# Attention B with transposed keys and values, own step tables for its first and last turn, and the second FFN begun inside the last turn

## Chip, core and metric

The kernel runs on one core of one Trainium2 chip, in one launch. The metric is the device time of that launch in microseconds (us). A core has five engines that run their own instruction queues and meet through semaphores: PE (TensorE, matrix products and transposes into the eight banks of PSUM), DVE (VectorE), ACT (ScalarE), POOL (GpSimd, which works on SBUF only here) and SP (SyncE, which here issues the loads and stores).

## What is computed

The input `x` has 2 batches of 512 rows with 512 channels, all float32. Four residual blocks follow each other:

```python
x = x + attn_a(layernorm(x), ...)     # one head of 128
x = x + ffn(layernorm(x), ...)        # inner width 1376, result truncated to int8
x = x + attn_b(layernorm(x), ...)     # 32 query heads, 8 key/value heads of 128
x = x + ffn(layernorm(x), ...)        # the same weights again
```

Attention B is

```python
q = hidden @ wq.T; k = hidden @ wk.T; v = hidden @ wv.T
q = q * cos + rotate_half(q) * sin;  k = k * cos + rotate_half(k) * sin
scores = q @ k.T / sqrt(128)          # scaled by key, causal mask, 4 query heads share a key head
out = (softmax(scores) @ v) @ wo.T
```

Each exact float32 product is made of three products in the fp32r format: every operand is split into a rounded part `hi` and the rest `lo`, and PE adds hi*lo, lo*hi and hi*hi.

## The kernel before

`build` places all tiles by hand and writes one instruction stream per engine. The stages are attention A, FFN 0, attention B, FFN 1.

Attention B runs 16 turns, `u = 2 * g + b`: key head `g` from 0 to 7, batch `b` 0 or 1. In a turn PE makes, for that head and batch, scores `s` (block `k` of 128 queries, head `h`; 16 pieces of three products), transposes of the probabilities `t` (10 groups of four), probability times value `pv` (10 pieces of three products), output projection `y` (4 pieces of 12 products), and beside it the keys, values and queries of the next turn: `kv` (4 pieces), `kt` (four transposes of the rotated keys) and `q` (four heads in two halves of six products). The order is written out by hand, one table per engine (`PE_UNIT`, `POOL_UNIT`, `ACT_UNIT`, `DVE_UNIT`, from line 320), with entries (step, turn offset, argument). `walk` runs a start-up table (`PE_FIRST` and its like), then group 0, a loop over groups 1 to 6, group 7, and `LAST_TURN`, a short list that all engines share. `unit_order` leaves steps out of the same unit table in the first turn (nothing of a turn before) and in the last one (no next turn), so their steps keep the places that they have in the middle. Layer norm steps `ln` of FFN 1 for tiles of 128 rows (a: statistics, b: centre, t: PE transposes, c: split into hi and lo) and the first weight split of FFN 1 (`gu`) stand in the unit tables too, and run in the last turn alone.

Keys and values: `kv` in PE's `run` multiplies a token block as the stationary operand with the 256 columns of key and value weights, 12 products of 256 columns per block, two blocks to a bank (banks 0 and 1). So keys and values arrive with tokens on the partitions. `kv_out` on ACT takes `v_hi` off the bank (L780), on DVE it rotates the keys with `tab_k` and makes `v_lo` (L1023 to L1028), once for each half. POOL adds the two rotation products (L597), PE transposes the keys into bank 2 (`kt`, L1335), and ACT and DVE split them into `k1` and `k2` (L785, L786, L1032 to L1040). Query heads use banks 0, 1, 2, 1 in this order and wait for what was in them: head 0 and 1 for `v_done`, head 2 for `k_done`. Scores use banks 3 and 4 in turn, and a score waits until DVE has taken the minimum of the one two before. On DVE, the minimum of a score (L1072) stands behind the reciprocal of the sum of the score before (L1096), which waits for ACT's exponential (L800).

FFN 1 starts with `chunk(0, 0)`: gate and up of batch 0, with the transposes of the last layer norm tile between the products of up, then batch 1. Its first gate and up come after all of attention B.

## Time and profile before

| | us |
|---|---|
| time, median of 3 runs | 1186.34 (1185.94 to 1186.40) |
| time of the profiled execution | 1185.11 |
| its span, first to last instruction | 1183.3 |
| PE busy in the span | 1152.6 (97%), 6030 matmuls |
| DVE busy | 847.8 (72%) |
| ACT busy | 650.4 (55%) |
| POOL busy | 456.3 (39%) |

The span lies 1.8 us under its own execution's time. Busy of PE is the union of its matmuls' durations. A matmul of 512 columns lasts 389 to 393 ns in the records while the next one starts some 0.23 us after it, so a break shorter than the difference can't be seen as idle time: it shows in the distances between starts.

### The profile page before, as it was taken

Reading aid. Unit: us, or ns where it says so; the run is one execution under the profiler, and the core shown is the slowest. Engines: PE = TensorE matmul, PEld = TensorE weight load, DVE = VectorE, ACT = ScalarE, POOL = GpSimd, SP = SyncE. Lnnn points to the kernel's source line nnn. Section 1 sums busy time; section 2 is a strip of 40 time slices with the busy share of each in tenths; the row PEclk is TensorE's granted clock in tenths of the full one; section 3 lists DMA queues with packets and bytes.
Section 4 is the critical chain, followed back from the end, with each engine's and each line's share of the span. In section 5 each row is a group of like instructions: output and inputs, shape, how many; then the busy total and the mean of one; then the engine's idle time right before and its main releaser. Section 6 shows DMA issues by size and latency. Waiting matters only on the chain.

```text
span 1183.3 us, 19535 instructions
## 1 busy us (share of the span) xinstructions
PE 1152.6 (97%) x6030; PEld 970.3 (82%) x6030; DVE 847.8 (72%) x2062; ACT 650.4 (55%) x1493; POOL 456.3 (39%) x378
## 2 busy tenths in 40 slices
PE   7889999989999999999999999999999999999998
PEld 6767888777888888888888888888888877788886
DVE  6668876987667676676766866767667688677655
ACT  3633442337666666665855765766666577443421
POOL 3515543554333432522622532344343150245422
PEclk8999999999999999999999999999999999999999
DMA  5102211101101100200200100110010020022101
GB/s 191 45 27 66 68 62 45 45 10 37 45 11 36 46 10 9 70 9 0 62 27 0 44 35 9 35 44 9 24 56 9 1 63 1 27 81 67 48 18 54
DMA packets 24810, 45.76 MB, mean 39 GB/s; under 512 B 2880, under 2 KB 3136, under 8 KB 24768
## 3 DMA queue, kind: packets, MB, share of 16 engines
q1 hardware_dynamic: 23904, 43.92, 12.3%
q10 hardware_dynamic: 864, 1.31, 0.3%
q8 instruction: 23, 0.38, 0.1%
q14 instruction: 19, 0.16, 0.0%
HBM read 43.12 MB, written 2.10 MB: 38 GB/s over the span
## 4 chain that ended last, share of the span: by engine, by line
PE 89%; DVE 7%; POOL 1%; issue 1%; ACT 1%; DMA 0%; POOLq 0%; DVEq 0%; ACTq 0%
PE bank L1115 18%; PE bank L1117 17%; PE bank L1116 17%; PE bank L1123 16%; PE bank L1126 8%; PE bank L1359 6%; PE bank L1273 2%; PE bank L1272 2%; DVE xn_tmp L857 1%; PE bank L1135 1%; PE bank L1335 1%; DVE stats L851 1%; DVE xn_lo L863 1%; POOL rstd L545 1%; DVE f_off L926 0%
## 5 line engine op out<-in xcount | busy, mean ns | idle before, releaser
L602 POOL TENSOR_TENSOR rq_cos<-rq_cos,rq_sin 128x512 f32<-128x512 f32 x64 | 82.6, 1291 | 377.3 <-DVE rq_sin L1051 377.3
L800 ACT ACTIVATE prob<-prob,nmax 128x128 f32<-128x128 f32 (+3 forms) x256 | 143.1, 559 | 87.3 <-DVE nmax L1072 86.6
L752 ACT ACTIVATE prob<-prob,rec 128x128 f32<-128x128 f32 (+3 forms) x256 | 140.9, 556 | 12.2 <-DVE rec L1096 12.1
L557 POOL TENSOR_TENSOR f_val<-f_val,f_sgn 128x512 f32<-128x512 f32 x59 | 76.2, 1292 | 179.5 <-DVE f_val L931 179.5
L1115 PE MATMUL bank<-xn_hi,wgu_lo 128*128 128x512 f32 x352 | 137.6, 391 | 2.0 <-DVE f_z L914 0.9
L1117 PE MATMUL bank<-xn_hi,wgu_hi 128*128 128x512 f32 x352 | 137.0, 389 | 0.0
L1116 PE MATMUL bank<-xn_lo,wgu_hi 128*128 128x512 f32 x352 | 137.0, 389 | 0.0
L1080 DVE TENSOR_TENSOR pt_lo<-bank,pt_hi 128x512 fp32r<-128x512 f32 x160 | 110.1, 689 | 17.8 <-ACT pt_hi L809 12.7
L809 ACT ACTIVATE pt_hi<-bank 128x512 fp32r<-128x512 f32 x160 | 93.1, 592 | 48.7 <-PE bank L1359 48.6
L1115 PE MATMUL bank<-xn_hi,wq_lo 128*128 128x512 f32 x256 | 102.8, 401 | 1.9 <-DVE v_lo L1028 1.9
L1072 DVE CUSTOM_DVE_ANT_0 prob<-bank,tab_m 128x256 f32<-128x256 f32 (+2 forms) x192 | 104.3, 543 | 0.0
L1117 PE MATMUL bank<-xn_hi,wq_hi 128*128 128x512 f32 x256 | 100.7, 393 | 0.0
L1116 PE MATMUL bank<-xn_lo,wq_hi 128*128 128x512 f32 x256 | 100.5, 393 | 0.0
L1123 PE MATMUL bank<-wo_lo,o_hi 128*128 128x512 f32 x256 | 100.2, 391 | 0.0
L1123 PE MATMUL bank<-wo_hi,o_hi 128*128 128x512 f32 x256 | 100.0, 391 | 0.0
L608 POOL TENSOR_TENSOR qT_lo<-rq_cos,qT_hi 128x512 fp32r<-128x512 f32 x64 | 83.3, 1301 | 30.5 <-ACT qT_hi L790 30.5
L1359 PE MATMUL bank<-ident,prob 128*128 128x128 f32 x640 | 93.8, 273 | 0.8 <-ACT prob L752 0.8
L1115 PE MATMUL bank<-k_hi,qT_lo 128*128 128x256 f32 (+2 forms) x256 | 88.6, 346 | 1.8 <-DVE nmax L1072 1.8
L710 ACT ACTIVATE f_abs<-f_z 128x512 f32<-128x512 f32 x44 | 27.8, 632 | 113.6 <-DVE f_z L914 111.9
L1090 DVE TENSOR_TENSOR x<-bank,x 128x512 f32<-128x512 f32 x64 | 44.3, 691 | 63.3 <-PE bank L1126 62.7
L1359 PEld LDWEIGHTS bank<-ident,prob 128*128 128x128 f32 x640 | 77.1, 140 | 11.2 <-ACT prob L752 1.5
L1096 DVE RECIPROCAL rec<-esum 128x1 f32<-128x1 f32 x256 | 41.0, 160 | 63.1 <-ACT prob L800 42.4
(146 smaller groups left out, 3106.1 us busy)
## 6 DMA issues: line engine op xcount, KB each, us to landing
raw<-weights SPq DMA_DIRECT2D x149, 256.0 KB, 2.7
out<-x SPq DMA_DIRECT2D x7, 256.0 KB, 2.0
x<-x ACTq DMA_DIRECT2D x4, 256.0 KB, 6.0
x<-x SPq DMA_DIRECT2D x4, 256.0 KB, 6.0
tab_q<-rope_q SPq DMA_DIRECT2D x1, 512.0 KB, 3.8
tab_k<-rope_k SPq DMA_DIRECT2D x1, 512.0 KB, 4.6
tab_m<-masks SPq DMA_DIRECT2D x1, 384.0 KB, 5.1
raw<-weights ACTq DMA_DIRECT2D x1, 256.0 KB, 6.8
```

Of the source, the lines that this page charges most:

```text
L608: pool.tensor_tensor(qT_lo[:, b, h, :], rq_cos[:, h % 2, :], qT_hi[:, b, h, :].bitcast(F32), ALU.subtract).then_inc(q_lo, 1)
L752: act.activation(prob[k % 2][:, h, 0:w], prob[k % 2][:, h, 0:w], ACT.Copy, scale=rec[:, k, h:h + 1]).then_inc(norm_done, 1)
L800: act.activation(prob[k % 2][:, h, 0:w], prob[k % 2][:, h, 0:w], ACT.Exp, bias=nmax[:, k, h:h + 1], scale=-1.0, accum_out=esum[:, k, h:h + ...
L809: act.activation(pt_hi[:, par, :], bank[5 + par][:], ACT.Copy).then_inc(pth_done, 1)
L1072: dve.tensor_tensor_reduce(p_out, src, causal[:, 512 - w:512], -SCALE, -LOWEST, ALU.add, ALU.min, nmax[:, k, h:h + 1]).then_inc(min_done, 1)
L1080: dve.tensor_tensor(pt_lo[:, par, :], bank[5 + par][:], pt_hi[:, par, :].bitcast(F32), ALU.subtract).then_inc(ptl_done, 1)
L1115: pe.matmul(out_ap, s_lo, m_hi, start=start and i == 0, stop=False)
L1116: pe.matmul(out_ap, s_hi, m_lo, start=False, stop=False)
L1117: r = pe.matmul(out_ap, s_hi, m_hi, start=False, stop=stop and i == n - 1)
L1123: pe.matmul(out_ap, a, b, start=start and i == 0, stop=False)
L1126: r = pe.matmul(out_ap, a, b, start=False, stop=stop and i == len(lo_terms) - 1)
L1359: r = pe.transpose(bank[5 + par][:, P * h:P * h + P], prob[k % 2][:, h, P * kt:P * kt + P], ident[:])
```

## The change

Four things are changed, and all tables of attention B are written anew.

1. `kv` swaps its operands: the weights of keys or of values are stationary, the 512 tokens of a batch stream. A piece is six products of 512 columns; two pieces make the transposed keys in bank 0, two the transposed values in bank 1. The keys need no transposes any more: DVE rotates them as it does the queries, with `tab_q` (`tab_k` and its load of 512 KB are gone), POOL adds, and ACT and DVE split them, now out of SBUF. The values are copied to SBUF by ACT (new tile `vT`), transposed by PE into bank 2 (`vt`) and split there by ACT and DVE.
2. The first turn gets own tables (`*_ZERO`, and a new `*_FIRST`), the last one too (`*_LAST`, with `LAST_TURN` in it). The layer norm steps leave the unit tables.
3. In the last turn PE makes gate and up of FFN 1 for chunk 0 and chunk 1 of batch 0, and chunk 0 of batch 1; FFN 1's own code skips these.
4. In the last turn `y` 1 goes to bank 2, since bank 1 is used by layer norm and by up.

```diff
 PE, kv:
-                    tok = slice(SEQ * b + P * t, SEQ * b + P * t + P)
-                    r = product(bank[t // 2][:, 2 * P * (t % 2):2 * P * (t % 2) + 2 * P],
-                                [(xn_hi[:, c, tok], xn_lo[:, c, tok], wkv_hi[:, c, :], wkv_lo[:, c, :])
-                                 for c in range(CK)])
+                    cols = slice(SEQ * b, SEQ * b + SEQ)
+                    r = product(bank[t // 2][:],
+                                [(wkv_hi[:, t // 2, c, :], wkv_lo[:, t // 2, c, :], xn_hi[:, c, cols],
+                                  xn_lo[:, c, cols]) for c in (2 * (t % 2), 2 * (t % 2) + 1)],
+                                start=t % 2 == 0, stop=t % 2 == 1)
 PE, q:
-                        elif h < 2:
-                            pe.wait_ge(v_done, 2 * u + h + 1)
-                        elif h == 2:
-                            pe.wait_ge(k_done, u + 1)
+                        elif h < 3:
+                            pe.wait_ge((k_rot, vT_done, v_done)[h], u + 1)
 PE, kt becomes vt:
-                    pe.wait_ge(kv_rope, u + 1)
+                    pe.wait_ge(vT_done, u + 1)
...
-                        r = pe.transpose(bank[2][:, P * t:P * t + P], rk_cos[:, t, :], ident[:])
+                        r = pe.transpose(bank[2][:, P * t:P * t + P], vT[:, P * t:P * t + P], ident[:])
 PE, new step gu:
+                    fb, i, j = arg
+                    pe.wait_ge(lo_done, lo_f[1] + 2 * i + 2)
+                    if i:
+                        pe.wait_ge(f_zd, NB * NI + 1)
+                    else:
+                        pe.wait_ge(ln_lo, 3 * NT + TB * (fb + 1))
+                        if fb == 0:
+                            pe.wait_ge(*((y_res, TB * u + 1) if j == 0 else (vT_done, u + 1)))
+                    gate_up(fb, j, i, i, bank[2 * fb + j][:], (f_gate, f_up)[j])
 ACT:
+                elif what == "vT":
+                    act.wait_ge(kv_done, 2 * u + 2)
+                    need(act, vt_done, u)
+                    act.activation(vT[:], bank[1][:], ACT.Copy).then_inc(vT_done, 1)
...
+                    act.activation(v_hi[:, b].rearrange("p t d -> p (t d)"), bank[2][:], ACT.Copy)\
+                       .then_inc(vh_done, 1)
 DVE:
+                elif what == "k_rot":
+                    dve.wait_ge(kv_done, 2 * u + 1)
+                    need(dve, kh_done, u)
...
+                    dve.tensor_tensor(rk_cos, bank[0][:], tab_q[:, 0, :], ALU.mult)
+                    dve.tensor_tensor(rk_sin[0:half, :], bank[0][half:P, :], tab_q[half:P, 1, :], ALU.mult)
+                    dve.tensor_tensor(rk_sin[half:P, :], bank[0][0:half, :], tab_q[0:half, 1, :], ALU.mult)\
+                       .then_inc(k_rot, 1)
+                elif what == "v":
+                    dve.tensor_tensor(v_lo[:, b].rearrange("p t d -> p (t d)"), bank[2][:],
...
-                    dve.tensor_tensor(k2_tmp[:], bank[2][:, 0:P], colscale, ALU.mult).then_inc(k2_scaled, 1)
-                    dve.tensor_tensor(k1_lo[:, b, 0:P], bank[2][:, 0:P], k1_hi[:, b, 0:P].bitcast(F32),
+                    dve.tensor_tensor(k2_tmp[:], rk_cos[:, 0:P], colscale, ALU.mult).then_inc(k2_scaled, 1)
+                    dve.tensor_tensor(k1_lo[:, b, 0:P], rk_cos[:, 0:P], k1_hi[:, b, 0:P].bitcast(F32),
...
-                    dve.tensor_tensor(k2_lo[:, b, P:SEQ], bank[2][:, P:SEQ],
+                    dve.tensor_tensor(k2_lo[:, b, P:SEQ], rk_cos[:, P:SEQ],
 PE's tables:
+        PE_FIRST = [
+            ("q", 0, (0, 0)), ("ln", 0, ("t", 2, 5)), ("q", 0, (0, 1)), ("kv", 0, 0), ("q", 0, (1, 0)),
+            ("q", 0, (1, 1)), ("q", 0, (2, 0)), ("kv", 0, 1), ("ln", 0, ("t", 2, 6)), ("ln", 0, ("t", 2, 7)),
+            ("q", 0, (2, 1)), ("q", 0, (3, 0)), ("kv", 0, 2), ("kv", 0, 3), ("q", 0, (3, 1)), ("vt", 0, 0),
+        ]
+        PE_ZERO = [
+            ("kv", 1, 0), ("s", 0, (0, 0)), ("s", 0, (0, 1)), ("kv", 1, 1), ("kv", 1, 2), ("s", 0, (0, 2)),
+            ("s", 0, (0, 3)), ("s", 0, (1, 0)), ("kv", 1, 3), ("q", 1, (0, 0)), ("s", 0, (1, 1)),
+            ("s", 0, (1, 2)), ("t", 0, (0, 0)), ("q", 1, (0, 1)), ("pv", 0, (0, 0)), ("s", 0, (1, 3)),
+            ("s", 0, (2, 0)), ("q", 1, (1, 0)), ("vt", 1, 0), ("q", 1, (1, 1)), ("s", 0, (2, 1)),
...
+        PE_LAST = [
+            ("s", 0, (0, 0)), ("pv", -1, (2, 2)), ("s", 0, (0, 1)), ("s", 0, (0, 2)), ("t", -1, (3, 0)),
...
+            ("y", 0, 1), ("s", 0, (3, 1)), ("gu", 0, (0, 0, 0)), ("t", 0, (2, 0)), ("s", 0, (3, 2)),
+            ("t", 0, (2, 1)), ("s", 0, (3, 3)), ("pv", 0, (2, 0)), ("gu", 0, (0, 0, 1)), ("t", 0, (2, 2)),
+            ("pv", 0, (2, 1)), ("ln", 0, ("t", 3, 4)), ("pv", 0, (2, 2)), ("t", 0, (3, 0)), ("t", 0, (3, 1)),
+            ("y", 0, 2), ("pv", 0, (3, 0)), ("t", 0, (3, 2)), ("pv", 0, (3, 1)), ("ln", 0, ("t", 3, 5)),
+            ("t", 0, (3, 3)), ("pv", 0, (3, 2)), ("pv", 0, (3, 3)), ("y", 0, 3), ("ln", 0, ("t", 3, 6)),
+            ("gu", 0, (0, 1, 0)), ("ln", 0, ("t", 3, 7)), ("gu", 0, (0, 1, 1)), ("gu", 0, (1, 0, 0)),
+            ("gu", 0, (1, 0, 1)),
+        ]
```

On DVE the first table begins with the statistics of layer norm tile 7, the rotation of query head 0, the centring of tile 7 and the rotation of head 1, as before; then come the split of tile 6, `k_rot`, head 2, the split of tile 7, `k`, head 3 and `v`. In the unit table DVE's `k` stands behind the score minimum (1, 2) and in front of the split of the first output block.

## Rows read from the trace of the kernel before

**Rows 1.** The page, its first part.
```profile
PE 1152.6 (97%) x6030; PEld 970.3 (82%) x6030; DVE 847.8 (72%) x2062; ACT 650.4 (55%) x1493; POOL 456.3 (39%) x378
```

**Rows 2.** Busy time by stretch: stretch in us, busy us of each engine (instructions), clock, DMA.
```profile
235.40:258.10 22.70, 20.43 (x127) 17.78 (x126) 21.30 (x41) 6.08 (x12) 13.36 (x12) 1.00 0.05 13
258.10:300.10 42.00, 39.03 (x213) 33.41 (x212) 29.56 (x88) 29.11 (x71) 20.32 (x17) 0.96 0.11 33
300.10:965.60 665.50, 665.03 (x3714) 569.99 (x3714) 468.06 (x1329) 423.11 (x1045) 246.81 (x194) 1.00 0.10 28
965.60:1022.90 57.30, 53.99 (x278) 41.71 (x277) 44.15 (x121) 36.14 (x84) 9.47 (x12) 1.00 0.04 10
```

**Rows 3.** PE's timeline, a kv piece and a q half: start us, duration us, what.
```profile
539.75 0.28 PE L1115 MATMUL bank<-wkv_hi,xn_lo 128*128 128x256 f32 x1
...
541.17 0.28 PE L1115 MATMUL bank<-k_hi,qT_lo 128*128 128x256 f32 x1
...
568.72 0.40 PE L1115 MATMUL bank<-xn_hi,wq_lo 128*128 128x512 f32 x1
...
570.10 0.39 PE L1123 MATMUL bank<-pt_hi,v_lo 128*128 128x512 f32 x1
```

**Rows 4.** What PE waited for between 235 and 300 us: total, times, longest.
```profile
PE bank L1115 <- DVE v_lo L1028: 1.9, 1, 1.9
PE bank L1135 <- DVE xn_tmp L857: 1.2, 1, 1.2
...
PE bank L1335 <- POOL xn_tmp L597: 1.0, 1, 1.0
```

**Rows 5.** Busy time by stretch again, behind the 1.9 us wait.
```profile
274.00:275.00 1.00, 1.00 (x5) 0.75 (x4) 0.26 (x3) 0.72 (x3) 0.65 (x1) 0.64 0.00 0
...
277.00:278.00 1.00, 1.00 (x7) 0.90 (x6) 0.89 (x4) 1.00 (x4) 0.00 (x0) 0.65 0.00 0
```

**Rows 6.** DVE's timeline in the start-up.
```profile
245.90 1.59 DVE L857 TENSOR_SCALAR xn_tmp<-x,mv,rstd 128x512 f32<-128x512 f32 x1
...
249.53 0.69 DVE L863 TENSOR_TENSOR xn_lo<-bank,xn_hi 128x512 fp32r<-128x512 f32 x1
...
263.00 0.16 DVE L1096 RECIPROCAL rec<-esum 128x1 f32<-128x1 f32 x1 [2.21 <-ACT prob L800]
```

**Rows 7.** ACT's timeline, the first exponential.
```profile
261.11 1.28 ACT L800 ACT_TABLE_LOAD   x1
```

**Rows 8.** PE's timeline, the end of the last turn and the start of FFN 1.
```profile
999.39 0.39 PE L1123 MATMUL bank<-pt_hi,v_lo 128*128 128x512 f32 x1
...
1004.03 0.66 PE L1359 MATMUL bank<-ident,prob 128*128 128x128 f32 x4 [0.33 <-ACT prob L752]
...
1013.56 0.63 PE L1135 MATMUL bank<-ident,xn_tmp 128*128 128x128 f32 x4 [0.60 <-issue]
...
1020.85 0.60 PE L1135 MATMUL bank<-ident,xn_tmp 128*128 128x128 f32 x4
1021.21 0.48 PE L1115 MATMUL bank<-xn_hi,wgu_lo 128*128 128x512 f32 x1
...
1022.95 0.47 PE L1115 MATMUL bank<-xn_hi,wgu_lo 128*128 128x512 f32 x1
```

**Rows 9.** DVE's timeline, the last output block and layer norm tile 7.
```profile
1016.96 0.69 DVE L1090 TENSOR_TENSOR x<-bank,x 128x512 f32<-128x512 f32 x1 [2.64 <-PE bank L1126]
...
1019.92 0.55 DVE L857 TENSOR_SCALAR xn_tmp<-x,mv,rstd 128x512 f32<-128x512 f32 x1 [0.66 <-POOL rstd L545]
```

**Rows 10.** DVE by tile `prob` in the middle turns: count, ns min/median/max, first and last start.
```profile
L1072 DVE CUSTOM_DVE_ANT_0 prob<-prob,tab_m x56: 272/279/1236, 301.1 to 931.8; 128x128 f32<-128x128 f32 x56
```

**Rows 11.** DVE's timeline again, the rounding of the scaled keys.
```profile
255.37 1.02 DVE L1036 CAST k_hi<-k_tmp 128x128 fp32r<-128x128 f32 x1
```

**Rows 12.** DVE's instructions grouped by line and shape: busy us, mean ns, idle before.
```profile
L1049 DVE TENSOR_TENSOR rq_cos<-bank,tab_q 128x512 f32<-128x512 f32 x64 | 44.1, 688 | 6.0 <-PE bank L1117 6.0
L1028 DVE TENSOR_TENSOR v_lo<-bank,v_hi 128x256 fp32r<-128x256 f32 x32 | 13.3, 415 | 0.0
```

More of the change, by code:

```diff
@@ L624, in _ @@
             ffn(0)
[L625 to L626 removed]
+            walk(pool, run, POOL_FIRST, POOL_ZERO, POOL_UNIT, POOL_LAST)
             ffn(1)
```

230 lines of the change are left out of this document (106 added, 124 removed), and 140 rows, old and new, of tables (ACT_LAST, ACT_UNIT, ACT_ZERO, DVE_FIRST).

## The prediction

> **What bounds the kernel now.** I began with the page's busy shares: PE is busy for 97% of the span and the next engine, DVE, for 72% [rows 1]. So time can be saved in two ways only: less work for PE, or fewer breaks in it. Second came the busy time by stretch. The 14 middle turns (665.5 us, 47.5 us each) have 0.47 us of visible idle time on PE in all; the start-up with the first turn has 22.70 - 20.43 + 42.00 - 39.03 = 5.24 us, the last turn up to the second FFN 57.30 - 53.99 = 3.31 us [rows 2]. The middle is at PE's pace, the two ends are not. Third, the distance between starts on PE's timeline, since durations overlap: a `kv` piece of 12 products of 256 columns takes 541.17 - 539.75 = 1.42 us (0.118 us each), a `q` half of six products of 512 columns takes 570.10 - 568.72 = 1.38 us (0.230 us each) [rows 3]. Last, PE's waits at the ends, one by one [rows 4, 8].
>
> **Fewer, longer products.** A turn's keys and values cost 48 x 0.118 = 5.68 us now. After the change they are 24 products of the same shape as those of `q`: 24 x 0.230 = 5.52 us [rows 3]. The difference is 0.16 us; it lies on PE, which sets the end, and comes 16 times: **-2.6 us**. The starts are rounded to 0.01 us, so a piece is uncertain by 0.01 and the term by 16 x 4 x 0.01 = 0.6 us: -2.0 to -3.2. The four transposes stay (values instead of keys), as does everything else PE does in a turn. By the Trainium skill, TensorE: Matmul & The Clock Gate, section Back-to-back issue gap, a product costs its columns at 2.4 GHz and a fixed 2.5 ns; with that formula the 24 products fewer would save an estimated 0.06 us a turn and 1.0 us in all. The rows show both shapes slower than that, and the short one by relatively more, so the sum does without it.
>
> **What leaves PE's path unchanged.** On DVE, the rotation of 512 keys costs three products of 0.69 us, as a query head's [rows 12], and `v_lo` one as wide: 2.76 us. Before there were eight operations of at most 0.42 us [rows 12], so 3.3 us at most: DVE's load hardly changes. ACT gains one 512-wide copy, about 0.6 us a turn, at 55% of busy time [rows 1]; PE waits for it only at `vt` and query head 1, in the unit table behind two `pv` pieces, block `y` 3 and more. I take 0. POOL's work is the same. If the cover fails, the next late thing is query head 1, which needs bank 1: at most the copy's 0.6 us per turn. The load of `tab_k` goes away while SP has little to do: 0.
>
> **The start-up and the first turn.** There are four waits, and the new tables don't remove all.
> (a) The transposes of layer norm tile 7 waited 1.2 us for DVE [rows 4]. DVE centres the tile from 245.90 to 247.49, directly behind the rotation of head 0 [rows 6]. The new table has the same three steps in the same order, and by then both orders have done seven `q` or `kv` pieces: gain 0.
> (b) The key transposes waited 1.0 us for POOL's sum [rows 4]; `vt` doesn't need it. But query head 3 now comes earlier and uses the bank of tile 6, which DVE frees at 249.53 + 0.69 = 250.22 [rows 6]. PE would be there at 247.5 + 0.36 + 1.38 = 249.2, with 0.36 us for four transposes (1021.21 - 1020.85) [rows 8]. It waits 1.0 us: a new wait for the old one, gain 0.
> (c) The third and the fourth score waited for minima. The fourth score needs the second minimum, that needs the first exponential's sum, and ACT first loads its table, 1.28 us [rows 7]; DVE itself stood idle for 2.21 us until 263.00 for it [rows 6]. No order of PE's changes that chain, and at 263.5 both orders have done three `kv` pieces and three scores: gain 0.
> (d) Query head 1 waited 1.9 us for `v_lo`, which stood on DVE behind a rotation [rows 4]. In the new kernel ACT's copy frees bank 1. This wait goes. With it goes what followed: PE's clock fell from 2.4 GHz to half of it behind this break, and the stretches from 274 to 278 us ran at 0.64, 0.50, 0.50 and 0.65 of full speed [rows 5] (the two rows between read 0.50 each), which is 0.36 + 0.50 + 0.50 + 0.35 = 1.7 us lost. Together 3.6 us. Against it stand two new waits: the score (1, 0) now follows directly behind (0, 3) and waits for the minimum of (0, 2), which takes 0.16 us of reciprocal and 0.28 of minimum on DVE [rows 6, 10] and an exponential before them, against 0.36 us of products: I take 0.7; and head 0 waits for `k_rot` on DVE (2.07 us long, behind the fourth score's scaling), 0.6 us. Left are 2.3 us. (c) and these two waits stand close together, so the clock may fall there instead; I take 0.7 off for it. **-1.6 us**, between -3.6 (no new wait) and +2 (all three new waits at twice their price and the clock falls too).
>
> **The last turn.** From 999.39 to 1004.03 PE does three `pv` and one transpose group, 3 x 0.69 + 0.36 = 2.43 us of work in 4.64 us: 2.2 us lost while the last probabilities are normalised [rows 8]. In the new order the up product of chunk 0 (12 x 0.23 = 2.76 us) and a layer norm transposition stand in this place, so PE has 2.43 + 2.76 + 0.36 = 5.5 us of its own work for a chain of 4.6: the loss goes, **-2.2**. Behind the last `pv` PE stood idle for 0.60 us before the transposes of tile 6 [rows 8]; now `y` 3 stands there and waits for ACT's `o_hi` about as long, but it no longer has the tile in front of it: -0.3. Tile 7's centring left DVE at 1019.92 + 0.55 = 1020.47, 3.5 us after the start of the residual sum, with another split of 0.6 us in front of it; now 2.9 us, against 0.36 + 12 x 0.23 = 3.1 us of PE work: just hidden [rows 9]. And the 0.36 us between the last up product (1021.21 + 6 x 0.23 = 1022.59) and 1022.95 [rows 8] goes, as gate and up of chunk 1 cover the split: -0.4. Of the stretch's 3.31 us of visible idle time at most half lies in the turn's first half; there DVE is nearly always busy (44.15 of 57.30 us in the whole stretch) [rows 2] and its work is the same: -0.8. Sum **-3.7 us**, between -6 (nothing lost) and -1 (the waits move to other places). FFN 1 itself does the same products; PE sets its pace before and after.
>
> **The middle turns.** All tables are new, so each of 14 turns can gain or lose. What PE can't show as idle is at most 0.16 us for each break (0.39 us of duration against 0.23 between starts). I take 0, with -0.2 to +0.3 us a turn, -3 to +4 in all.
>
> **The sum.** -2.6 - 1.6 - 3.7 = -7.9 us. The profiled execution, 1185.11 us, would come to 1177.2; its time lies 1.2 us under the median, so I forecast the median at 1186.34 - 7.9 = **1178.4 us**.
>
> **Rivals.**
> A, slower: DVE's splitting of the keys blocks. Three of its operations now read two tiles of SBUF, where before one input came from a bank. The one score minimum that reads two SBUF tiles lasted 279 ns in the median but up to 1236 [rows 10]; a cast out of SBUF took 1.02 us when POOL was at work [rows 11]. The Trainium skill says the same: GPSIMD Engine Reference, section Specifications, has GpSimd's SBUF interfaces shared with VectorE when the latter has two SBUF inputs. Price: three operations by up to 0.96 us (1.236 - 0.279) are 2.9 us of DVE per turn; `k` stands in front of the split of an output block and a score minimum. Behind it PE has `y` 3 and two query halves before it needs the next minimum, so I expect it hidden. It decides from 7.9 / 15 = 0.53 us of PE time per turn; at 0.9 us the time is 1178.4 + 13.5 = 1192. For it: POOL works 37% of the middle [rows 2]. Against: DVE is busy for 70% only. Chance 0.08.
> B, only the products gain: the waits at both ends move and are not shortened, since DVE and the exponential's table load stay: 1186.3 - 2.6 = 1183.7. For it: (a) to (c) above. Against: the 1.9 us wait and the 4.6 us chain have a named cover now. Chance 0.12; half of it falls within 0.2%.
> C, the middle loses 0.3 us a turn: 1178.4 + 4.2 = 1182.6. Chance 0.15.
> D, the ends close and the middle gains too: -2.6 - 3 - 5.5 - 2 = -13.1, 1173.2. Chance 0.12.
> E, the swapped products aren't faster, the rest comes: 1181. Chance 0.05, with the forecast's side.
>
> **How the numbers follow.** The forecast has 0.48. A time within 0.2% (2.4 us, about what a measurement of this kernel can tell from no change) lies between 1184.0 and 1188.7: half of B and a tail of C, 0.08. Slower: A, 0.08. Faster: 0.84. The range takes in the forecast's bounds, C, E and half of B and D: 1173.5 to 1184.0.
>
> **What the profile would show.** PE has about 5650 matmuls, those of `wkv` with 512 columns, six in 1.38 us. The wait for `v_lo` near 271 us and the half clock behind it are gone, but the waits for tile 7 and for the fourth score stand. PE's spacing has no hole between the last score and the transposes of its probabilities. The middle stretch is 14 x 0.16 = 2.3 us shorter. Wrong would be: waits for `nmax` in the middle turns, or DVE operations of `k` far above 0.3 us with PE idle behind them (A); a clock below 1.00 in the middle.

## The result and the profile after

The changed kernel takes 1173.20 us (median of 4 runs, 1172.74 to 1175.20) against 1186.37 before: ratio 0.9891, 95% interval 0.9874 to 0.9909. That is 13.2 us less. The forecast was 1178.4 with a range from 1173.5 to 1184.0: the direction is right, the gain is 5 us larger than forecast, and the median falls 0.3 us outside the range; the four times lie on both sides of its edge. The profiled execution took 1173.65 us, 11.5 us less than that of the kernel before.

The page of the kernel after, its head and first part; it answers to [rows 1]:

```profile
span 1171.5 us, 18674 instructions
...
PE 1144.5 (98%) x5646; PEld 951.0 (81%) x5646; DVE 851.4 (73%) x1998; ACT 659.7 (56%) x1493; POOL 457.9 (39%) x378
```

PE has 384 matmuls fewer (16 x 24) and 8 us less busy time. ACT has 9 us more, for the copies into `vT`, and DVE and POOL 4 and 2 us more. The span is 11.8 us shorter.

To see where, both kernels have to be cut at places where they have done the same work. I took starts on PE's timeline: the first product of attention B, the first score (0, 0) of each turn, and the start of chunk 1, batch 1 of the second FFN (its 73rd gate or up product). The timeline of the kernel after at four of these places:

```profile
234.63 0.39 PE L1204 MATMUL bank<-xn_hi,wq_lo 128*128 128x512 f32 x1
...
295.84 0.28 PE L1204 MATMUL bank<-k_hi,qT_lo 128*128 128x256 f32 x1
...
906.87 0.28 PE L1204 MATMUL bank<-k_hi,qT_lo 128*128 128x256 f32 x1
...
954.25 0.28 PE L1204 MATMUL bank<-k_hi,qT_lo 128*128 128x256 f32 x1
```

And of the kernel before, the same (300.15 and 919.53 are the first scores of turns 1 and 14, 965.67 that of the last turn, 1033.93 the chunk):

```profile
235.48 0.28 PE L1115 MATMUL bank<-wkv_hi,xn_lo 128*128 128x256 f32 x1
...
300.15 0.28 PE L1115 MATMUL bank<-k_hi,qT_lo 128*128 128x256 f32 x1
...
919.53 0.28 PE L1115 MATMUL bank<-k_hi,qT_lo 128*128 128x256 f32 x1
...
965.67 0.28 PE L1115 MATMUL bank<-k_hi,qT_lo 128*128 128x256 f32 x1
...
1033.93 0.39 PE L1115 MATMUL bank<-xn_hi,wgu_lo 128*128 128x512 f32 x1
```

| stage | before | after | change | forecast |
|---|---|---|---|---|
| up to attention B | 235.5 | 234.6 | -0.9 | 0 |
| start-up and first turn | 63.2 (64.7 less one K/V piece of 1.5) | 61.2 | -2.0 | -1.6 - 2 x 0.16 = -1.9 |
| turns 1 to 13, each | 47.64 | 47.00 | -0.64 | -0.16 |
| turns 1 to 14 | 667.0 (665.5 and the piece) | 658.4 | -8.6 | -2.2 |
| last turn, to chunk 1, batch 1 | 68.3 | 66.6 | -1.7 | -3.7 |
| from there to the end | 149.4 | 150.7 | +1.3 | 0 |

(The K/V piece: before, the first piece of the next unit stands ahead of the first score of a turn, after, behind it.) The first row is chance: in the 15 kernels below, whose work before attention B is hardly changed, it starts between 234.3 and 237.9 us, and most of that spread is there early on, as the 91st matmul of the kernel starts between 24.5 and 28.3 us. So times of two kernels that differ by less than about 2 us say little, and below I read the stages.

The middle gave 8.6 us where 2.2 were forecast, and the last turn and what follows gave 0.4 where 3.7 were forecast.

What PE waited for in the kernel after, from 235 to 300 us (total, times, longest); it answers to [rows 4]:

```profile
PE bank L1204 <- DVE nmax L1164: 2.1, 2, 1.7
PE bank L1224 <- DVE xn_tmp L947: 1.0, 2, 0.7
PE bank L1204 <- DVE xn_lo L953: 0.8, 1, 0.8
```

The waits for `v_lo` (1.9 us) and for POOL's key sum (1.0) are gone; the fourth score still waits for a minimum (1.7 us) and the layer norm transposes for DVE (0.7 us at tile 5 and 0.3 at tile 7, where tile 7 alone had 1.2), and there is a new wait of 0.8 us: query head 3 waits for tile 6 to leave its bank. The same view from 950 us to the end:

```profile
PE bank L1204 <- DVE f_z L1004: 0.9, 1, 0.9
PE bank L1204 <- POOL wgu_lo L626: 0.9, 1, 0.9
PE bank L1212 <- ACT o_hi L902: 0.7, 1, 0.7
PE bank L1224 <- DVE xn_tmp L947: 0.3, 1, 0.3
PE bank L1215 <- DVE pt_lo L1172: 0.3, 1, 0.3
```

The first two are new. Their places on PE's timeline:

```profile
1020.81 0.47 PE L1204 MATMUL bank<-xn_hi,wgu_lo 128*128 128x512 f32 x1 [0.95 <-DVE f_z L1004]
...
1027.47 0.49 PE L1204 MATMUL bank<-xn_hi,wgu_lo 128*128 128x512 f32 x1 [0.93 <-POOL wgu_lo L626]
```

Chunk 1, batch 1 waits until the gated product of chunk 0, batch 1 has left banks 2 and 3, because batch 0 of chunk 1, which stood between them, is done already. Some seven microseconds later chunk 2 waits for the low halves of its weights. In the second FFN of the kernel before neither wait was there. Its first FFN had both, since chunk 1, batch 0 is done early there in both kernels; from 60 to 235 us:

```profile
PE bank L1115 <- DVE f_z L914: 0.9, 1, 0.9
PE bank L1115 <- POOL wgu_lo L538: 0.9, 1, 0.9
```

### The profile page after: what moved, and what is told of

It is laid out like the page before. It is cut to its first block, busy times and chain, and to the rows that moved or that the text cites. A ratio compares the mean times of both kernels' runs of the same rounds, so it can differ in the third digit from the quotient of the medians.

```text
span 1171.5 us, 18674 instructions
## 1 busy us (share of the span) xinstructions
PE 1144.5 (98%) x5646; PEld 951.0 (81%) x5646; DVE 851.4 (73%) x1998; ACT 659.7 (56%) x1493; POOL 457.9 (39%) x378
## 4 chain that ended last, share of the span: by engine, by line
PE 88%; DVE 7%; POOL 2%; ACT 1%; issue 1%; DMA 0%; POOLq 0%; DVEq 0%; ACTq 0%
PE bank L1204 18%; PE bank L1206 18%; PE bank L1205 17%; PE bank L1212 16%; PE bank L1215 8%; PE bank L1445 6%; PE bank L1350 2%; PE bank L1349 2%; DVE xn_tmp L947 1%; PE bank L1224 1%; DVE stats L941 1%; POOL rstd L633 1%; DVE xn_lo L953 1%; DVE f_off L1016 1%; DVE f_val L1021 1%
## 5 line engine op out<-in xcount | busy, mean ns | idle before, releaser
L837 ACT ACTIVATE prob<-prob,rec 128x128 f32<-128x128 f32 (+3 forms) x256 | 137.8, 553 | 7.2 <-DVE rec L1188 7.1
L797 ACT ACTIVATE f_abs<-f_z 128x512 f32<-128x512 f32 x44 | 27.8, 632 | 118.8 <-DVE f_z L1004 118.8
L1206 PE MATMUL bank<-k_hi,qT_hi 128*128 128x256 f32 (+2 forms) x256 | 82.8, 323 | 0.0
```

The costliest lines, as they stand in the source:

```text
L837: act.activation(prob[k % 2][:, h, 0:w], prob[k % 2][:, h, 0:w], ACT.Copy, scale=rec[:, k, h:h + 1]).then_inc(norm_done, 1)
L1206: r = pe.matmul(out_ap, s_hi, m_hi, start=False, stop=stop and i == n - 1)
```

## The experiments

All stages of all runs in one table (us; "first" is the start-up with the first turn, "turn" the mean of turns 1 to 13, "tail" from chunk 1, batch 1 to the end of the span):

| kernel | time | first | turn | last | tail |
|---|---|---|---|---|---|
| before | 1186.4 | 64.7 | 47.64 | 68.3 | 149.4 |
| after | 1173.2 | 61.2 | 47.00 | 66.6 | 150.7 |
| `e1_kv256` | 1179.3 | 60.4 | 47.31 | 66.5 | 150.7 |
| `e7_old_pe_order` | 1210.6 | 61.7 | 49.41 | 66.6 | 150.8 |
| `e2_unit_first` | 1174.5 | 60.3 | 46.99 | 66.5 | 150.7 |
| `e3_ffn_late` | 1183.2 | 61.3 | 47.05 | 73.5 | 150.7 |
| `e5_before_last` | 1183.8 | 64.7 | 47.65 | 66.5 | 150.7 |
| `e6_before_kv_later` | 1185.5 | 63.1 | 47.51 | 68.3 | 149.3 |
| `e6b_before_kv_kt_later` | 1190.1 | 63.1 | 47.83 | 68.3 | 149.3 |
| `e11_kt_no_wait` | 1182.4 | 63.0 | 47.46 | 68.3 | 149.3 |
| `e14_kt_bank_early` | 1191.2 | 63.1 | 48.01 | 69.5 | 149.4 |
| `e4_exp_early` | 1172.5 | 59.5 | 47.00 | 66.5 | 150.7 |
| `e8_banks56` | 1177.1 | 61.3 | 47.09 | 65.4 | 151.8 |
| `e9_three` | 1176.7 | 59.5 | 47.09 | 65.4 | 153.4 |
| `e10_three_unit` | 1176.2 | 59.6 | 47.01 | 65.4 | 151.8 |
| `e13_exp_halves` | 1172.8 | 60.6 | 47.07 | 66.6 | 149.5 |
| `e12_exp_banks_halves` | 1171.0 | 59.5 | 47.00 | 65.4 | 150.3 |

Kernels with the same code for the middle turns read 46.99 to 47.09: a turn's mean is good to 0.1 us. The stage "first" of `before`, `e5_before_last` and `e7_old_pe_order` holds a K/V piece of 1.4 to 1.5 us that the other kernels do behind the first score; compare it with that taken off.

### The middle turns: the shape of the products

```diff
-  r = product(bank[t // 2][:], [... xn_hi[:, c, cols] ... for c in (2 * (t % 2), 2 * (t % 2) + 1)], ...)
+  half = slice(256 * (t % 2), 256 * (t % 2) + 256)
+  cols = slice(SEQ * b + half.start, SEQ * b + half.stop)
+  r = product(bank[t // 2][:, half], [... xn_hi[:, c, cols] ... for c in range(CK)])
```

> The changed kernel (median 1173.2 us, 47.00 us per middle turn) with one thing undone: a piece of keys or values is again 12 products of 256 columns, still with transposed output, in the new order. Theory of spacing: a product of 256 columns starts 0.118 us after the one before, one of 512 columns 0.2285, so a middle turn becomes 48 x 0.118 - 24 x 0.2285 = 0.2 us longer (47.2) and the time 16 x 0.2 = 3 us longer: 1176.4. Rival: the short products were the whole gain of the middle turns (0.64 us each, before 47.64 us); then a turn comes to 47.6 us and the time to 1183.

Measured: 1179.26 us, ratio to before 0.9941 (0.9924 to 0.9957), between the two expectations. A turn takes 47.31 us, 0.31 more than after, nearer to the first; the 48 products take 5.73 us a turn where the 24 take 5.48, which is 0.25 of it, and the other 0.06 is within the scatter of a turn's mean. The shape is worth 0.31 us a turn, about twice what I took for it. The rest of the 0.64 us is not the shape.

### The middle turns: the order

```diff
   PE_UNIT = [ the whole table of the kernel before, with ("vt", 1, 0) in the place of ("kt", 1, 0) ]
```

> The changed kernel with the PE unit table of the kernel before (layer norm steps left out, vt where kt was); the tables of DVE, ACT and POOL stay new. Theory of order: 0.43 us of the 0.64 us that a middle turn gained are short waits of PE that went because PE's steps stand elsewhere; then a middle turn is 47.3 to 47.5 us, with half of the turns longer as before where the keys' weights are late, and the time is 5 to 7 us longer (1178 to 1180). Rival: PE's order has no part in it and the waits went because keys need no transposes and POOL's sum is off PE's path; then a turn stays at 47.0 to 47.1 us and the time within 2 us of 1173.2.

Measured: 1210.57 us, ratio 1.0212 (1.0188 to 1.0236); a turn takes 49.4 us, outside both expectations. What PE waited for from 300 to 950 us:

```profile
PE bank L1216 <- DVE pt_lo L1173: 11.6, 13, 1.8
PE bank L1446 <- ACT prob L838: 8.4, 13, 0.6
```

PE's old order does not fit the new order of DVE and ACT, whichever is better. This run says nothing on what the new order is worth; it says that one engine's table can't be judged without the others'. So I went the other way, from the kernel before.

In its records the turns alternate between 47.45 and 47.85 us, and PE has no visible idle time in either. But some products start late all the same. A product lasts 0.39 us in the records and the next starts 0.23 us after it, so a wait of up to 0.16 us behind it leaves no gap. Only the distance between starts shows it. The key transposes of the kernel before, on PE's timeline:

```profile
561.84 0.40 PE L1117 MATMUL bank<-xn_hi,wq_hi 128*128 128x512 f32 x1
562.28 0.63 PE L1335 MATMUL bank<-ident,xn_tmp 128*128 128x128 f32 x4
```

They start 0.44 us after the product ahead, not 0.23. Over turns 1 to 13 they are 0.10 to 0.21 us late, 0.15 in the mean. POOL's sum, which they read, and DVE's residual of output block 3, which frees their bank 2:

```profile
560.68 1.30 POOL L597 TENSOR_TENSOR xn_tmp<-xn_tmp 128x512 f32<-128x512 f32 x1
...
561.45 0.69 DVE L1090 TENSOR_TENSOR x<-bank,x 128x512 f32<-128x512 f32 x1
```

The sum ends at 561.98, the residual at 562.14: both are late, within 0.16 us of each other. The other such place is the first K/V piece, every second turn, when its weights' low half is split late:

```profile
584.20 0.40 PE L1126 MATMUL bank<-pt_lo,v_hi 128*128 128x512 f32 x1
584.65 0.38 PE L1115 MATMUL bank<-wkv_hi,xn_lo 128*128 128x256 f32 x1
```

Two runs move these two entries of the table before.

```diff
-  ("kv", 1, 0), ("s", 0, (0, 0)), ("s", 0, (0, 1)), ("pv", -1, (2, 2)), ("kv", 1, 1),
+  ("s", 0, (0, 0)), ("s", 0, (0, 1)), ("kv", 1, 0), ("pv", -1, (2, 2)), ("kv", 1, 1),
```

> The kernel before with the first of these two moves alone (the K/V piece behind the second score product). Theory 1: the alternation of the turns goes and their mean falls by 0.2 us, 2.8 us in all (1183.5); the other half of the gain stays out. Theory 2: 47.65 and 1186.4 stay.

Measured: the alternation is gone (turns of 47.4 to 47.6), the mean falls by 0.13 us a turn; expected were 0.2. Before attention B this profile is 2.2 us later than that of the kernel before, so its single time, 1185.47, shows only part.

```diff
+  (the same, and)
-  ("kt", 1, 0), ("s", 0, (2, 1)),
+  ("s", 0, (2, 1)), ("kt", 1, 0),
```

> The kernel before, with two entries of TensorE's unit table moved: the first K/V piece of the next unit behind the second score product (the late hi/lo split of its weights then has 1 us more), and the key transposes behind the score product (2,1) (0.5 us more for GpSimd's rotated-key sum). Theory 1 (what the middle turns gained beyond the product shape, some 0.32 of 0.64 us a turn, is short waits ahead of a few products that the records show as long products and not as idle TensorE): the turns' alternation 47.44/47.86 us goes, their mean falls from 47.65 to 47.3 (47.2 to 47.45), the kernel takes 1181.5 us (1179.5 to 1184). Theory 2 (the rest of the gain lies in the products themselves, in fewer or shorter ones, and what looks like waiting is the records' own scatter): the mean stays within 0.05 of 47.65 and the time within 1 us of 1186.4.

Measured: 1190.08 us, ratio 1.0034 (1.0020 to 1.0048), 47.83 us a turn: slower, outside both expectations. The start of the transposes was no longer late, but a query product a little further on starts 0.46 us late in every turn. It is the first of query head 2, which uses bank 2 behind the keys:

```profile
568.29 0.28 DVE L1040 TENSOR_TENSOR k_lo<-k_tmp,k_hi 128x128 fp32r<-128x128 f32 x1
...
568.71 0.47 PE L1115 MATMUL bank<-xn_hi,wq_lo 128*128 128x512 f32 x1 [0.29 <-DVE k_lo L1040]
```

The transposes now stand half a microsecond later, the splits that read bank 2 follow them, and the last of these ends at 568.57, just ahead of the query product. Moving work on PE alone costs more than the wait that it saves.

So the next two runs take the waits themselves away. They keep the first K/V piece where `e6_before_kv_later` has it, and they leave out the sine part of the rotated keys, so their output is another. First the wait for POOL's sum:

```diff
-  pool.tensor_tensor(rk_cos, rk_cos, rk_sin, ALU.add).then_inc(kv_rope, 1)
+  pool.tensor_tensor(rk_sin, rk_cos, rk_sin, ALU.add).then_inc(kv_rope, 1)
...
-  pe.wait_ge(kv_rope, u + 1)
+  pe.wait_ge(kv_rot, 2 * u + 2)
```

> The kernel before with the first K/V piece behind the second score product (as in the earlier run of that edit alone, mean turn 47.51 us), and besides with the key transposes reading the cosine part of the rotated keys, which VectorE writes, while GpSimd puts its sum of the two parts elsewhere: the transposes don't wait for GpSimd any more, nothing is moved and no instruction is added or taken away on TensorE. The sine part of the rotated keys is left out of what follows, so the output is another. Theory (the transposes' hidden wait for GpSimd's sum is 0.15 us of each turn, as the excess of the product ahead of them shows): mean turn 47.36 (47.30 to 47.40). Rival (something else, such as the weights' queue or the next query product's bank, is as late): 47.48 to 47.55.

Measured: 47.46 us a turn, 0.05 less than without the edit: between the two expectations. The transposes still start 0.31 to 0.44 us behind the product ahead (0.37 in the mean), now waiting for the residual, as the next run shows. I had read the wait by the engine that I expected and had not looked for a second one that ends at nearly the same time. So this run also has that residual one step earlier on DVE:

```diff
-  ("ln", 0, ("c", 3, 1)), ("s", 0, (1, 3)), ("y", -1, 3), ("s", 0, (2, 0)), ("kt", 1, 0),
+  ("ln", 0, ("c", 3, 1)), ("y", -1, 3), ("s", 0, (1, 3)), ("s", 0, (2, 0)), ("kt", 1, 0),
```

> The kernel of the run before it (key transposes without GpSimd's sum, first K/V piece later), and VectorE's residual of output product 3, which frees bank 2 for the key transposes, one step earlier in VectorE's table, ahead of the score step (1,3). In the kernel before it ends at 562.14 us and the transposes start at 562.28; GpSimd's sum ends at 561.98, so the two waits stood one behind the other and taking away one gave 0.05 us a turn. Theory (with both away the transposes start 0.14 to 0.19 us earlier): mean turn 47.30 to 47.35 (from 47.46). Rival (VectorE's score step, 0.7 us later, now holds up ScalarE's exponentials and with them the next transposes of probabilities): 47.45 to 47.8. The sine part of the rotated keys is left out again.

Measured: 48.01 us a turn. Both expectations hold, each in its place. PE's timeline of this kernel:

```profile
563.40 0.39 PE L1118 MATMUL bank<-xn_hi,wq_hi 128*128 128x512 f32 x1
563.63 0.60 PE L1336 MATMUL bank<-ident,xn_tmp 128*128 128x128 f32 x4
...
564.41 0.34 PE L1118 MATMUL bank<-k_hi,qT_hi 128*128 128x384 f32 x1
565.16 0.66 PE L1360 MATMUL bank<-ident,prob 128*128 128x128 f32 x4 [0.42 <-ACT prob L752]
```

The transposes now start 0.23 us behind the product ahead: the wait for bank 2, 0.14 us in the mean, is gone. But the next transposes of probabilities come 0.57 us late in each of 13 turns: DVE's score step is 0.7 us later, and with it ACT's work on the probabilities, for which PE waits here. The wait was real, and in the old tables it could not be removed without another.

In the kernel after, both are apart. The residual and the transposes (of values now) there:

```profile
554.17 0.69 DVE L1182 TENSOR_TENSOR x<-bank,x 128x512 f32<-128x512 f32 x1 [1.10 <-PE bank L1215]
```

```profile
555.66 0.39 PE L1206 MATMUL bank<-xn_hi,wq_hi 128*128 128x512 f32 x1
555.89 0.60 PE L1421 MATMUL bank<-ident,vT 128*128 128x128 f32 x4
```

The bank is free at 554.86, one microsecond before it is wanted, and the distance is 0.23 us.

### The start-up and the first turn

```diff
-  turn(0, 0, first_table + zero_table, (True, False))
+  again = [s for s in unit_order(table, 0, False) if s[1] != -1 and (s[0], s[2]) != ("norm", (0, 0))]
+  turn(0, 0, first_table + again, (True, False))
```

> The changed kernel with its start-up tables kept, but the first turn again made from the unit tables, less the steps that belong to a turn before. If the first turn's own tables carry the gain of the first stage (1.95 us beside the start of attention B), the stretch from the first query product to the first score of turn 1 grows by 2 us or more from 61.2 us. Rival: that gain came with bank 1 being freed by ACT's copy instead of by DVE, which stays here; then it grows by less than 1 us.

Measured: first stage 60.3 us, 0.9 less than after, but that is not the order. Four profiles have after's own code for this stage: after with 61.2 us, `e3_ffn_late` and `e8_banks56` with 61.3, and `e7_old_pe_order` with 60.3 (61.7 less its K/V piece of 1.4). In after PE's clock fell to half at 263 us. In the two with 61.3 it stayed at full, but one score minimum on DVE lasted 1.40 us instead of 0.28. In the fourth neither happened. POOL and DVE in after, then in `e3_ffn_late`:

```profile
265.56 1.45 POOL L685 TENSOR_TENSOR xn_tmp<-xn_tmp 128x512 f32<-128x512 f32 x1 [4.22 <-DVE xn_tmp L1115]
...
265.59 0.28 DVE L1164 CUSTOM_DVE_ANT_0 prob<-prob,tab_m 128x128 f32<-128x128 f32 x1
```

```profile
267.59 1.29 POOL L683 TENSOR_TENSOR xn_tmp<-xn_tmp 128x512 f32<-128x512 f32 x1 [4.22 <-DVE xn_tmp L1113]
...
267.63 1.40 DVE L1162 CUSTOM_DVE_ANT_0 prob<-prob,tab_m 128x128 f32<-128x128 f32 x1
```

The first product of probability and value starts 36.0 us after the first product of attention B in after, 35.9 in the two with the slow minimum, and 35.0 in the one with neither. So the half clock costs 1.0 us here and the slow minimum 0.9, and without both the two orders take the same 60.3 us. With the next edit they are equal too (59.6 and 59.5 in `e10_three_unit` and `e9_three`). The first turn's own step tables give nothing. What is left for the gain of this stage is the shape of two K/V sets, 0.6 us, and the wait for bank 1, which ACT's copy now frees; no run takes that copy alone.

```diff
-  ("ln", 0, ("c", 2, 6)), ("q_out", 0, 0),
+  ("exp", 0, 0), ("ln", 0, ("c", 2, 6)), ("q_out", 0, 0),
...
+  elif what == "exp":
+      act.activation(esum[:, 0, :], mhalf[:, :, 0], ACT.Exp)
```

> The kernel after, with one tiny Exp of 4 values at the head of ScalarE's first table, while it waits for the layer norm of attention B, so that the Exp table (1.28 us) is loaded there and not ahead of the first probabilities. Theory (that load is what ends the 1.9 us wait ahead of the fourth score product): that wait falls to 0.5 to 0.8 us, the first stage from 61.2 to 59.9 us, the time by 1.3 us (up to 3 where a clock dip of TensorE behind it goes too). Rival (VectorE, which does the scaled queries and the reciprocals of the same stretch, is as late as ScalarE): the wait moves to another row and the first stage stays within 0.3 us.

Measured: the table loads at 239.05, where ACT is idle, and the wait at the fourth score falls from 1.73 us to 0.98, less than expected: ACT is early now, and what is left is the second score's minimum on DVE, 0.94 us where others take 0.28. The first stage takes 59.5 us in three of the four kernels that have this edit with the first turn's own tables, and 60.6 in the fourth, `e13_exp_halves`, where the minimum above lasted 1.41 us. Like against like (no half clock, fast minimum) that is 59.5 against 60.3 us: the edit gives 0.8 us, as much as the wait fell, and not 1.3. The theory holds at this smaller size; the other 0.9 us of the difference to after is the half clock, which this profile doesn't have.

### The last turn

```diff
   PE_LAST:  the six early ("gu", 0, ...) steps, now behind ("ln", 0, ("t", 3, 7)), at the table's end
   ACT_LAST: ("silu", 0, 0) at the end;  DVE_LAST: ("z", 0, 0) at the end
```

> The changed kernel with all six early products of FFN 1 moved behind the last layer norm tile, in the alternating order of the kernel before (ACT's silu and DVE's first product moved to the ends of their tables with them). Theory: they fill the wait for the last probabilities (2.2 us) and for tile 7 (2.8 us here, as nothing else stands between the last output block and the tile), so the last turn up to the common point grows by 4 to 5 us from 66.6 us and the time comes to about 1178. Rival: the waits are set by DVE and only move; then it grows by under 2 us.

Measured: the last stage takes 73.5 us, 7.0 more than after, where the theory had 4 to 5. Its waits from 955 us on:

```profile
PE bank L1222 <- issue: 2.7, 1, 2.7
PE bank L1443 <- ACT prob L835: 2.2, 1, 2.2
PE bank L1202 <- DVE f_z L1002: 0.9, 1, 0.9
```

The 2.2 us are the last probabilities, as the kernel before had them [rows 8], and the 2.7 us layer norm tile 7; two more products start 0.8 us late each behind the first of these. The early FFN products are what covers both. But this kernel comes out 5 us worse than the kernel before in the same stage: the new order without the cover is worse than the old order.

```diff
   before, with the four *_LAST tables, the steps "gu", "silu" and "z", and y_bank(k, last) of after
```

> The kernel before with the new last turn alone: the four last-turn tables, the early gate and up products of the second FFN, and the head-3 output bank of the last turn, while the K/V shape, the first turn and the middle turns stay as they were. Prediction on record: the last turn (to the second chunk's gates of batch 1) shorter by 3.7 us, 1182.7. What the two traces show: shorter by 1.7 us, 1184.7. If the last turn gains only with the new middle tables behind it: no change, 1186.4.

Measured: last stage 66.5 us, 1.8 less than before, and tail 150.7, 1.3 more. The last turn's tables alone give what they give in the kernel after, and take the same back. (Of its single time, 1183.83 us, 1.0 us is won before attention B.) They don't depend on the middle.

```diff
-  need(pe, f_zd, done - 1)
+  other = n and isinstance(i, int) and i == 1 and b == 1
+  if not other:
+      need(pe, f_zd, done - 1)
...
-  gate_up(b, j, i, par, bank[2 * b + j][:], (f_gate, f_up)[j])
+  gate_up(b, j, i, par, bank[5 + j if other else 2 * b + j][:], (f_gate, f_up)[j])
```

> The kernel after, with the second FFN's chunk 1, batch 1 gate and up products in banks 5 and 6 (free since the last output products) in place of banks 2 and 3, whose silu and product of chunk 0, batch 1 they wait for now. Theory (the early products of batch 0 brought chunk 1 forward until this pair of banks is the bound, 0.9 to 1.2 us): the wait at that place goes, the time falls by 0.9 to 1.2 us. Rival (the next thing, the down products of chunk 0 or the wait for the same silu a product later, takes it back): the hole moves on by one product and the time stays within 0.3 us.

Measured: the last stage falls by 1.2 us and the tail grows by 1.1. The wait for `f_z` is gone, and this stands in its place, alone:

```profile
PE bank L1204 <- POOL wgu_lo L626: 2.1, 1, 2.1
```

The rival holds. (Of its single time, 1177.09 us, 2.3 us lie before attention B.) The two waits of 0.9 us are one chain: chunk 2's weights can be split when chunk 0's products are done, and POOL does it behind the sign product of chunk 0, batch 1. Freeing PE earlier only lets it wait longer for the same split.

The split's two halves can be waited for one by one. This run has the early table too:

```diff
-  if b == 0:
-      pe.wait_ge(lo_done, lo_f[n] + 2 * i + 2)
...
   for j in range(2):
+      if b == 0:
+          pe.wait_ge(lo_done, lo_f[n] + 2 * i + 1 + j)
```

> The kernel after with the Exp table loaded early (its run alone: first stage 59.46 us in place of 61.21), and with TensorE's wait for the low halves of an FFN chunk's weights parted in two: the gate products wait for the gate's half only, the up products for the other. Theory (chunk 2 of both FFNs waits 0.9 us for GpSimd's two splits of 1.35 us, which come behind the sign products of the chunk before): both waits of 0.9 us go, 1.8 us in all, with the table's 1.3 to 1.75 us 1169.6 to 1170.1. Rival (VectorE, whose queue then has the next gate product's silu and product to do, is as late): the second wait moves behind the chunk and 0.9 us or less is won, 1171 to 1171.5.

Measured: 1172.81 us, ratio 0.9890 (0.9874 to 0.9907), where 1169.6 to 1170.1 were expected. Both waits of 0.9 us for the weights are gone from the profile and the tail is 1.2 us shorter, as the theory has it. The first FFN gains the same: from the 271st matmul of the kernel to the first of attention B it takes 165.8 us, in after 167.0. But this profile reaches attention B 2.1 us later than after all the same, and its first stage and middle are 1.1 us (the slow minimum) and 1.0 us above those of the same code elsewhere. By the whole time the run is inconclusive, by the stages it is not.

The last kernel has this edit, the early table and the banks 5 and 6 together.

> The same two edits, and the second FFN's chunk 1 batch 1 gates in banks 5 and 6, which alone only turned 0.9 us of waiting for a free bank and 0.9 for the low weights into 2.1 us for the low weights. Theory (with the wait parted, the low weights of the gate come 1.35 us sooner, so that 0.75 of those 2.1 us are left): 0.15 to 1.0 us faster than without the banks, 1169.0 to 1169.7. Rival (GpSimd's queue stays the bound, since the split stands behind the sign products): same within 0.3 us as without the banks.

Measured: **1171.04 us** (1169.92 to 1171.36), ratio 0.9874 (0.9858 to 0.9891), on the same chip 1.8 us less than without the banks. That is more than expected; 1.1 us less in the last stage and 0.8 more in the tail are the edit's own, the rest lies in the first stage and the turns, where the run before it had its slow minimum and its scatter. Its waits from 950 us on:

```profile
PE bank L1214 <- ACT o_hi L904: 0.7, 1, 0.7
PE bank L1206 <- POOL wgu_lo L626: 0.7, 1, 0.7
```

0.7 us of the 2.1 are left, as worked out. This is the fastest kernel of the study. Against after the intervals overlap, and the stages say where it is faster: 1.3 us in the first FFN, 1.7 in the first turn (0.9 of it because the clock didn't fall), 1.1 in the last, 0.4 in the tail.

Two more runs had the banks, the early table and K/V pieces 2 and 3 ahead of query product (3, 0), with both ways to order the first turn:

```diff
-  ("q", 0, (2, 1)), ("q", 0, (3, 0)), ("kv", 0, 2), ("kv", 0, 3), ("q", 0, (3, 1)),
+  ("q", 0, (2, 1)), ("kv", 0, 2), ("kv", 0, 3), ("q", 0, (3, 0)), ("q", 0, (3, 1)),
```

> The same three edits (Exp table early, K/V pieces 2 and 3 ahead of query product (3,0), banks 5 and 6) with the first turn's own step tables kept. Sum of the three: 2.7 to 3.5 us less than the kernel after, 1169.7 to 1170.5. If the own tables of the first turn are worth anything, it is faster than the kernel with the unit tables in the first turn by over 0.3 us; if they are worth nothing, within 0.3 us of it.

> Four edits of the kernel after at once: the Exp table loaded early, the K/V pieces 2 and 3 ahead of query product (3,0) of the first turn, the second FFN's chunk 1 batch 1 gates in banks 5 and 6, and the first turn ordered by the unit tables. If each is worth what it was found or expected to be (1.3, 0.5 to 1.0, 0.9 to 1.2, 0 to 0.9): 1170 us (1169 to 1171.5). If the first-turn edits cover the same time: 1171.5 to 1172.5.

Measured: 1176.66 and 1176.20 us, both slower than expected by some 6 us. The first stage is the same with the pieces moved as without (59.5); the wait for the bank of tile 6 only gives way to one for ACT's `vT`, 0.9 us. The tail is 1.1 us longer, as with the banks alone, and in `e9_three` another 1.6: there PE's clock was at 0.91 of full speed between 1015 and 1035 us, where the 2.1 us wait is. Attention B starts at 236.0 and 237.7 in them, 1.4 and 3.1 us later than in after, and the turns of `e9_three` are 1.2 us longer in all. With these parts the two spans add up; the medians lie 0.6 and 1.3 us above the profiled executions, and no trace shows where.

## Why the prediction was right or wrong

**What missed.** The median fell 5.2 us below the forecast. By the stages, rounded to 0.1 us each, the middle turns gave 6.4 us more than forecast and the last turn with what follows 3.3 us less. Another 0.9 us lie before attention B, and the two medians are 1.3 us further apart than the two profiled spans. These last two are chance: without them the time would have been about 1175.4, inside the range, with the same step wrong.

**The products.** "-2.6 us" was too little: the shape measured 0.31 us a turn, 5.0 in 16. I had read one undisturbed piece of each shape, 1.42 and 1.38 us. Over a whole turn the 512-wide products of the keys and values stand 0.2285 us apart, and 48 of the short ones 0.1194. The mean over turns, not one piece, would have given 48 x 0.1194 - 24 x 0.2285 = 0.25. By the Trainium skill, TensorE: Matmul & The Clock Gate, section Back-to-back issue gap, the distances of isolated products would be 0.216 and 0.109 us. Both measure more here, and by the measured distances the 24 products fewer save four times the 0.06 us that the formula gives.

**The middle turns.** Here the forecast failed: "I take 0, with -0.2 to +0.3 us a turn". I had written that a break of up to 0.16 us can't show as idle, and then looked for no such breaks. The distances between starts in the trace of before had them: 0.10 to 0.21 us at the key transposes in every turn, 0.22 at the first K/V piece in every second one. The runs put 0.31 of the 0.64 us on the shape and 0.13 on the later K/V piece; the wait for bank 2, 0.14, is shown in its place and is absent after, but could not be taken away alone. These add up to 0.58 us, with each turn's mean uncertain by 0.1. The missed term is about 0.3 us x 14 = 4 us; with the shape's 2.4 it makes up the 6.4 us.

**The start-up and first turn**: -1.6 forecast (with two K/V sets -1.9), -2.0 measured; the steps named came, but the sum is right in part by luck. (a) Tile 7 is where it was: its transposes start 12.1 us after the first product of attention B before and 11.9 after, so DVE sets the time, and the wait of 1.2 us is now 0.7 at tile 5 and 0.3 at tile 7. (b) The new wait of head 3 for the bank of tile 6 came, 0.8 us for 1.0. (c) The fourth score starts 28.0 us behind the same point before and 27.8 after, behind the same load:

```profile
260.01 1.28 ACT L890 ACT_TABLE_LOAD   x1
```

(d) The `v_lo` wait went, and from the fourth score to the end of the stage 1.7 us are won. Of the two new waits the one at (1, 0) came smaller than taken (0.33 us is visible for 0.7). That of head 0 for `k_rot` shows nowhere in this profile, but as 0.26 to 0.31 us in the eight others with this order, for 0.6. And the clock fell at another place, as I had allowed for, right behind these waits:

```profile
264.00:265.00 1.00, 1.00 (x5) 0.81 (x5) 0.97 (x3) 0.00 (x0) 0.00 (x0) 0.50 0.00 0
265.00:266.00 1.00, 1.00 (x4) 0.81 (x3) 0.84 (x4) 0.29 (x1) 0.44 (x1) 0.50 0.00 0
```

The sum has 1.7 us won from the clock and only 0.7 set against it. The clock fell in both profiles, so this net 1.0 us didn't come in the pair that was compared; the smaller waits and the larger shape made up for it. In an execution of the kernel after without the fall it does come: 60.3 us for the stage in place of 61.2.

**The last turn.** "-3.7 us" was twice the measured 1.7 in the stage, and 1.3 of it went behind. By how much later than undisturbed each product starts, the turn's first half gave 1.1 us (forecast 0.8), the last probabilities 1.7 (2.2), and the split at the end 0.3 (0.4); `y` 3 costs 0.3 more, where 0.3 less was forecast. That is 2.8 us, and the holes are gone by the cover named. What failed is "FFN 1 itself does the same products; PE sets its pace before and after". I costed the products that were moved forward and not the place that they left. Ahead of the third chunk stand DVE's and ACT's chain (silu, product) and POOL's split, which cost the same as before and had chunk 1, batch 0 as cover. That is 0.9 + 0.9 us of new visible waits; by the starts the first takes 1.1 us of the stage and the second makes the 1.3 us behind it. The trace of before had the price in its first FFN, which already works in this order.

**The rivals.** A is refuted for the middle: none of DVE's key operations blocks. Those of `k_tmp` by tile (ns minimum, median, maximum):

```profile
L1124 DVE TENSOR_TENSOR k_tmp<-xn_tmp,tab_m x16: 286/288/609, 254.3 to 926.7; 128x128 f32<-128x128 f32 x16
```

Its mechanism is real, at the one score minimum a turn that reads two SBUF tiles. POOL's sum starts 0.03 us ahead of it, and either DVE's operation lasts 1.40 us and POOL's 1.29, or DVE's 0.28 and POOL's 1.45. That agrees with the sharing of SBUF interfaces that the Trainium skill has (GPSIMD Engine Reference, section Specifications). In the middle turns of after it lasted 1.40 us four times, and those turns are at most 0.1 us longer than the others; in the first turn it cost 0.9 us in three kernels. B and C are refuted by the middle, E by the 256-column run. D had the time right (1173.2, chance 0.12) by luck and the reason only in part: the middle gained, by three times as much as D had (6.4 us beyond the forecast's products for 2), but the ends did not close. The range should have reached to D and not to half of it; it was the one rival on the side where the error lay.

## What to carry to other kernels

Where an engine's operations overlap, its idle time is not what it loses: compare the distance between starts with that of an undisturbed row, over a whole turn, before calling a loop bound by it. When such a late start is found, look at every semaphore that the instruction waits for; two ended within 0.16 us of each other here, and taking away one gave 0.05 of 0.15 us. And when work is moved forward as cover, cost the place it leaves too: what it covered there (a bank, a split of weights) comes up as a wait, which here took back 2.4 of the 2.8 us that the last turn had won. And before two kernels are compared by a stage of a few microseconds' difference, compare the clock and the longest single operations in both: two profiles of the same code took 61.2 and 61.3 us here for two different reasons, and a third 60.3.

## What the runs showed of the hardware

- Behind a group of transposes the first product is followed by the next 0.08 us later than usual (0.31 us for 512 columns, where 0.23 is usual), in all kernels and at about ten places a turn; no wait explains it. The pattern in the kernel after:

```profile
547.21 0.60 PE L1445 MATMUL bank<-ident,prob 128*128 128x128 f32 x4
547.56 0.48 PE L1212 MATMUL bank<-pt_hi,v_lo 128*128 128x512 f32 x1
547.87 0.40 PE L1212 MATMUL bank<-pt_hi,v_hi 128*128 128x512 f32 x1
```

- A break of about 2 us on PE was followed by half clock in some executions and not in others. Behind the `v_lo` wait of 1.9 us it fell in all six profiles that have the old start-up. In the eleven with the new one, where the longest wait is 0.9 to 1.7 us, it fell in one, that of after. Behind the 2.1 us wait in the second FFN it fell in `e9_three` and not in `e8_banks56` and `e10_three_unit`; there the starts of 512-wide products went from 0.23 to 0.43 us apart for seven products, and the tail is 1.6 us longer.
- DVE's score minimum and POOL's sum of the rotated keys both read two SBUF tiles, and POOL's starts 0.03 us ahead in every turn of the kernel after. In the same kernel the pair then lasts either 0.28 us on DVE and 1.45 on POOL, or 1.40 and 1.28, where DVE's ends just behind POOL's.
